# First token group of a projection stage, tile by tile: statistics, normalisation, transposes and low halves interleaved

## The diff under test

The first group (n = 0) is worked tile by tile: VectorE takes the statistics of the next tile, normalises this one and then computes the low halves of the tile before. The mean, variance and 1/sqrt are computed for each tile by itself. The transposes of tiles 1 and 2 go to the four banks of the products (ps_qk), which the first group doesn't yet need, so only tile 3 waits for a bank (until tile 0's low halves are done). GpSimd starts its first weight split only after all four normalisations. ScalarE moves the first tile before it makes the high part of weight block 0. The other groups keep their order.

```diff
--- before.py
+++ after.py
@@ -295,6 +295,9 @@
         eps_done = sem("eps_done")
         rstd_done = sem("rstd_done")
         xn_done = sem("xn_done")
+        aggr_first = sem("aggr_first")
+        eps_first = sem("eps_first")
+        rstd_first = sem("rstd_first")
         tr_done = sem("tr_done")
         xt_hi_done = sem("xt_hi_done")
         xt_done = sem("xt_done")
@@ -311,6 +314,10 @@
         qk_stored = [sem(f"qk_stored{i}") for i in range(2)]
         v_stored = [sem(f"v_stored{i}") for i in range(2)]
 
+        def turn_bank(n, t, half):
+
+            return ps_qk[(t - 1) * 2 + half] if n == 0 and 0 < t < TPG - 1 else ps_t[half]
+
         def x_tile(n, t):
             return x[bass.ds((n * TPG + t) * P, P), :]
 
@@ -352,16 +359,34 @@
             dve.wait_ge(aggr_done, n + 1)
             dve.tensor_scalar(var_eps, mean_var[:, :, 1], EPS, None, ALU.add).then_inc(eps_done, 1)
 
+        def first_stats(dve, t):
+            dve.wait_ge(x_in[t], 16)
+            for half in range(2):
+                last = dve.bn_stats(stats[:, t, half, :], xin[:, t, half * 512:(half + 1) * 512])
+            last.then_inc(stats_done, 1)
+            dve.wait_ge(stats_done, t + 1)
+            dve.sem_inc(passed, 1)
+            dve.bn_aggr(mean_var[:, t, :], stats[:, t].rearrange("p a b -> p (a b)")).then_inc(aggr_first, 1)
+            dve.wait_ge(aggr_first, t + 1)
+            dve.tensor_scalar(var_eps[:, t:t + 1], mean_var[:, t, 1:2], EPS, None, ALU.add).then_inc(eps_first, 1)
+
+        def first_rstd(pool, t):
+            if t == 0:
+                pool.wait_ge(rstd_done, 1)
+            pool.wait_ge(eps_first, t + 1)
+            pool.tensor_tensor(rstd[:, t:t + 1], var_eps[:, t:t + 1], minus_half[:, t:t + 1], ALU.pow
+                               ).then_inc(rstd_first, 1)
+
         def normalise(dve, n, t):
-            if t == 0:
+            if n == 0:
+                dve.wait_ge(rstd_first, t + 1)
+            elif t == 0:
                 dve.wait_ge(rstd_done, n + 2)
             dve.tensor_scalar(xin[:, t, :], xin[:, t, :], mean_var[:, t, 0:1], rstd[:, t:t + 1],
                               ALU.subtract, ALU.mult).then_inc(xn_done, 1)
 
         def group_rstd(pool, n):
             pool.wait_ge(eps_done, n + 1)
-            if isinstance(n, int) and n == 0:
-                pool.wait_ge(rstd_done, 1)
             pool.tensor_tensor(rstd, var_eps, minus_half, ALU.pow).then_inc(rstd_done, 1)
 
 
@@ -479,7 +504,10 @@
         def _(pool):
             pool.sem_inc(sin_done, CREDIT)
             pool.memset(minus_half, -0.5).then_inc(rstd_done, 1)
-            group_rstd(pool, 0)
+            for t in range(TPG):
+                first_rstd(pool, t)
+            pool.sem_inc(rstd_done, 1)
+            pool.wait_ge(xn_done, TPG)
             for i in POOL_SPLITS:
                 split_low(pool, i, pool_split)
             def body(n, j, last):
@@ -507,15 +535,16 @@
                 for half in range(2):
                     act.wait_ge(tr_done, (n * TPG + t) * 2 + half + 1)
                     act.activation(xt_hi[buf][:, half * 4:half * 4 + 4, t * P:(t + 1) * P],
-                                   ps_t[half][:].rearrange("p (k s) -> p k s", k=4),
+                                   turn_bank(n, t, half)[:].rearrange("p (k s) -> p k s", k=4),
                                    ACT.Copy).then_inc(xt_hi_done, 1)
 
             def split_high(i):
                 act.wait_ge(weights_in[i], 16)
                 act.activation(blocks[i][1], stage[i], ACT.Copy).then_inc(w_hi_done, 1)
 
+            move(0, 0, 0)
             split_high(0)
-            for t in range(TPG):
+            for t in range(1, TPG):
                 move(0, t, 0)
             for i in range(1, len(blocks)):
                 split_high(i)
@@ -562,14 +591,19 @@
                 for half in range(2):
                     dve.wait_ge(xt_hi_done, (n * TPG + t) * 2 + half + 1)
                     at = (slice(None), slice(half * 4, half * 4 + 4), slice(t * P, (t + 1) * P))
-                    dve.tensor_tensor(xt_lo[buf][at], ps_t[half][:].rearrange("p (k s) -> p k s", k=4),
+                    dve.tensor_tensor(xt_lo[buf][at], turn_bank(n, t, half)[:].rearrange("p (k s) -> p k s", k=4),
                                       xt_hi[buf][at].bitcast(F32), ALU.subtract).then_inc(xt_done, 1)
 
-            group_stats(dve, 0)
+            first_stats(dve, 0)
             for t in range(TPG):
+                if t + 1 < TPG:
+                    first_stats(dve, t + 1)
                 normalise(dve, 0, t)
-            for t in range(TPG):
-                xt_low(0, t, 0)
+                if t >= 1:
+                    xt_low(0, t - 1, 0)
+            dve.sem_inc(aggr_done, 1)
+            dve.sem_inc(eps_done, 1)
+            xt_low(0, TPG - 1, 0)
             for i in DVE_SPLITS:
                 split_low(dve, i, dve_split)
             dve.wait_ge(consts_in, 32)
@@ -646,10 +680,11 @@
                 pe.wait_ge(xn_done, n * TPG + t + 1)
                 for half in range(2):
 
-                    pe.wait_ge(xt_done, (n * TPG + t - 1) * 2 + half + 1 + CREDIT)
+                    if n > 0 or t == TPG - 1:
+                        pe.wait_ge(xt_done, (n * TPG + t - 1 if n > 0 else 0) * 2 + half + 1 + CREDIT)
                     for c in range(4):
                         k = half * 4 + c
-                        last = pe.transpose(ps_t[half][:, c * P:(c + 1) * P],
+                        last = pe.transpose(turn_bank(n, t, half)[:, c * P:(c + 1) * P],
                                             xin[:, t, k * P:(k + 1) * P], idn[:])
                     last.then_inc(tr_done, 1)
```

## The computation

```python
def _layernorm(x, axis=-1, eps=1e-05):
    m = jnp.mean(x, axis=axis, keepdims=True)
    v = jnp.var(x, axis=axis, keepdims=True)
    return (x - m) / jnp.sqrt(v + eps)
...
x = L0_attn_hidden_states                          # (2, 2048, 1024)
qkv = jnp.einsum('bsh,oh->bso', _layernorm(x), w_qkv) + b_qkv
# then rope, block-sparse causal attention, the dense product, norm, add,
# and the feed-forward part (base weight, router, top 2 of 8 low-rank experts), norm, add
```

## The kernel as it stood

| what | value |
|---|---|
| median of three runs | 3116.89 us (3116.46 to 3119.44) |
| the profiled execution: its own time | 3118.96 us |
| the profiled execution: span of the trace | 3117.3 us |
| TensorE busy (matmuls) | 3046.2 us, 98% |
| VectorE busy | 2030.2 us, 65% |
| ScalarE busy | 1332.5 us, 43% |
| GpSimd busy | 1720.1 us, 55% |
| mean granted TensorE clock | 0.989 |

### Its profile

One profiled execution on the slowest core, in us unless ns is written; L12 is line 12 of the kernel. 1 busy time (PEld: TensorE's weight loads), 2 busy tenths in 40 slices (PEclk: granted clock), 3 DMA queues, 4 the chain that ended last, 5 costly groups with the idle time before them and its releaser, 6 DMA issues. The chain is left out here.

```text
span 3117.3 us, 51111 instructions
## 1 busy us (share of the span) xinstructions
PE 3046.2 (98%) x18752; PEld 2170.1 (70%) x18752; DVE 2030.2 (65%) x4935; ACT 1332.5 (43%) x2535; POOL 1720.1 (55%) x1042
## 2 busy tenths in 40 slices
PE   6999999999999999999999999999989999999997
PEld 5888888755555555555555555555589999999997
DVE  7767776676666666666666666676256655555554
ACT  3222222256666666666666666666511111111111
POOL 2222222268888887888888888888722222222221
PEclk9999999999999999999999999999999999999998
DMA  5333333413213222232212321322253333222321
GB/s 178 120 119 115 127 122 107 132 43 92 59 39 80 69 72 54 57 78 73 64 46 63 92 59 46 79 66 68 75 160 85 85 81 82 82 81 82 81 82 41
DMA packets 214042, 259.94 MB, mean 83 GB/s; under 512 B 48160, under 2 KB 131616, under 8 KB 213792
## 3 DMA queue, kind: packets, MB, share of 16 engines
q1 hardware_dynamic: 213792, 256.68, 29.0%
HBM read 165.85 MB, written 90.24 MB: 82 GB/s over the span
## 5 line engine op out<-in xcount | busy, mean ns | idle before, releaser
L1297 ACT ACTIVATE probs<-ps_s 128x512 f32<-128x512 f32 (+2 forms) x1856 | 946.9, 577 | 507.6 <-PE ps_s L1379 473.0
L1238 POOL TENSOR_TENSOR total<-total,probs 128x2048 f32<-128x2048 f32 (+6 forms) x288 | 811.3, 2817 | 27.5 <-POOL total L1238 2.8
L1379 PE MATMUL ps_s<-qp,kp 97*128 97x512 f32 (+3 forms) x2368 | 760.7, 365 | 4.4 <-DMA qp<-max_row 2.1
L1379 PEld LDWEIGHTS ps_s<-qp,kp 97*128 97x128 f32 x2368 | 428.1, 191 | 283.4 <-ACT probs L1297 145.4
L235 DVE CUSTOM_DVE_ANT_0 masked<-ps_d,mask_diag 128x512 bf16<-128x512 f32 (+3 forms) x667 | 422.0, 638 | 171.4 <-PE ps_d L142 170.7
L1399 PE MATMUL ps_o<-probs,v_a 128*32 128x512 f32 (+7 forms) x4736 | 474.9, 493 | 8.0 <-POOL probs L1206 6.4
L142 PE MATMUL ps_d<-kp,qp 96*128 96x512 f32 (+3 forms) x1178 | 461.7, 395 | 1.9
L239 DVE TENSOR_REDUCE part_max<-ps_d 128x1 f32<-128x512 f32 (+2 forms) x511 | 318.8, 624 | 153.7 <-PE ps_d L142 151.3
L1593 POOL TENSOR_TENSOR single<-single 128x1 f32<-128x1 f32 x96 | 53.0, 552 | 549.9 <-DVE single L1676 549.9
L497 POOL TENSOR_TENSOR swapped<-swapped,cos_sin 128x512 f32<-128x512 f32 x80 | 126.9, 1586 | 352.8 <-DVE swapped L601 352.8
L1206 POOL TENSOR_SCALAR_AFFINE_SELECT probs<-probs 128x512 f32<-128x512 f32 x256 | 161.5, 637 | 233.6 <-ACT probs L1297 233.6
(11 more groups left out here) (158 smaller groups left out, 5318.9 us busy)
## 6 DMA issues: line engine op xcount, KB each, us to landing
qp<-q_hi SPq DMA_DIRECT2D x128, 256.0 KB, 3.9
xin<-x_dram SPq DMA_DIRECT2D x32, 512.0 KB, 4.1
q_hi<-hi SPq DMA_DIRECT2D x64, 256.0 KB, 2.0
q_lo<-lo SPq DMA_DIRECT2D x64, 256.0 KB, 2.3
qp<-q_lo SPq DMA_DIRECT2D x64, 256.0 KB, 4.5
o_all<-o_sb SPq DMA_DIRECT2D x64, 256.0 KB, 2.7
ctx_t<-o_all SPq DMA_DIRECT2D x32, 512.0 KB, 6.4
inv<-inv_sums SPq DMA_DIRECT2D x128, 128.0 KB, 6.1
```

Of the source, the lines that this page charges most:

```text
L1238: pool.tensor_tensor(into, into, probs[gs % 4][:, :, at:at + end - start], ALU.add).then_inc(added, 1)
L1297: act.activation(probs[gs % 4][:, h, cols], ps_s[tile % 3][:, cols], ACT.Exp).then_inc(exp_done, 1)
L1379: mm = pe.matmul(ps_s[tile % 3][:, at:at + end - start], kp[w // UPB % 2][0:3 * HD + 1, key * P:(key + 1) * P], qp[w % 4][0:3 * HD + 1, h, ...
```

## On the chip

Change in run time: -0.25%.

The changed kernel takes 3111.0 us (median of 12 runs, 3109.53 to 3112.74); the kernel before, in 12 runs beside it, takes 3118.32 us (3115.75 to 3119.86). The ratio is 0.9975, with a 95% interval of 0.9967 to 0.9983: 7.3 us less. The profiled execution took 3112.63 us with a span of 3110.9 us.

A forecast was written before the change was run, and what follows sets the result against it. From the second group on TensorE bounds the projection, so VectorE's arrival at that group's first normalisation, about 7.5 us earlier, sets the gain: 3116.9 - 7.5 = 3109.4 us, range 3105.5 to 3113.0.

The forecast's parts named there:

- GpSimd's first weight split had stretched a normalisation, worth about 4 us: First group on VectorE: one normalisation took 4987 ns against a median of 803; moving the split behind them saves about 4 us.
- The order by tiles fills the waits: First group on VectorE: low halves, none begun before 19.31 us, fill the waits for transposes and GpSimd's power; no separate size.
- Normalisations done near 17.2, low halves near 20.6, first product at 22.2 us, released by GpSimd's split: First group: VectorE's work replayed from 5.33 us; GpSimd's split from 17.3 to about 22 releases TensorE's first product, before 28.66.
- GpSimd's second split from 25.6, VectorE's last splits done near 35.5 us: Weight splits before the second group: ScalarE free some 8 us earlier; GpSimd's start moves from 33.36, VectorE's end from 43.0.
- The late load of the fifth block (block 4) does no harm: Weight loading: the load starts at 22 instead of 18.87 us, but its split waits for GpSimd's anyway.
- TensorE's wait of 3.75 us shrinks to under 3: TensorE's wait for the second group's first normalisation, which was to come about 7.5 us earlier.
- The slow products behind that wait: TensorE's products after its wait for the second group's normalisation; the prediction's sum has no term for them.
- The strongest way to the other side: the split would stretch the last low halves: Opening: stretched low halves and later fifth block leave VectorE's splits in place; 3118 us or a little more; slower had 0.03.

## Afterwards

### Why the prediction was right

The main cause of the measured 7.3 us is that VectorE came to the second group's first normalisation 7.37 us earlier (at 42.23 instead of 49.60 us): the transposes that wait for it start at 44.04 instead of 51.41 us, and the first v product and the first attention product are 7.4 us earlier too. The path to it runs over three engines. ScalarE comes free for the high part of weight block 1 at 20.09 instead of 27.78 us; VectorE splits blocks 1 and v, until 26.61 us (34.22 before); GpSimd's second split ends 4.5 us after that in both, and VectorE's last split 4.35 us after GpSimd's, at 35.44 instead of 43.06 us.

The time of TensorE's first product is not the cause. With TensorE held back by 2.2 us ahead of its first product, and nothing else changed, those transposes stayed (44.10 us), the first v product came 2.73 us earlier than in the changed kernel, and the total was 0.9961 of the kernel before, with an interval of 0.9949 to 0.9974: nothing was lost. With 2.29 us of work added to VectorE behind the first product's start, that product stayed and the transposes moved by 2.46 us. The same hold on TensorE in the kernel before moved the first product by 3.46 us and those transposes by 0.02 (with the 0.72 us by which that execution began later taken off).

Step by step (a slow product is one of the matmuls that follow each other at 0.43 us and not at 0.23):

- **GpSimd's first weight split had stretched a normalisation, worth about 4 us.** Right. With that split made to wait for the four normalisations in the kernel before, and nothing else changed, these took 2.98 instead of 7.16 us and the second group's transposes came 3.91 us earlier (4.18 if the 0.27 us by which that whole execution began later are taken off). With the same wait taken out of the changed kernel, the fourth normalisation took 4.32 instead of 0.80 us and the transposes came 3.61 us later.
- **The order by tiles fills the waits.** Right. The changed kernel without the wait for the normalisations, so with the new order and the four banks alone, had those transposes at 47.65 us, 3.76 us ahead of before. 3.91 and 3.76 sum to 7.67 by the stamps as they are, against 7.37 for the whole, and to 8.0 with the later starts of the two executions (0.27 and 0.05 us) taken off: the parts overlap by 0.3 to 0.6 us. Of the order's share the four banks made 1.40 us (with two banks the transposes start at 45.44 us). What the powers for one tile each and ScalarE's new order are worth by themselves was not measured.
- **Normalisations done near 17.2, low halves near 20.6, first product at 22.2 us, released by GpSimd's split.** Measured: 17.64, 20.92 and 22.35 us, the split ending at 22.25. The times were right, the sum behind them was not: 4.8 us of statistics, 1.6 of small steps, 3.2 of normalisations, 5.4 of low halves and two waits near 1 us, from 5.33 us on, make 22.3 and not 20.6 us. The mis-sized term is the waits: those at the end were 0.16 and 0.38 us. So the 20.6 came close in part by luck.
- **GpSimd's second split from 25.6, VectorE's last splits done near 35.5 us.** Measured: 25.67 and 35.44. That GpSimd's split took 5.42 us, as 5.36 before, is part of it: it ended 4.48 us after VectorE's v split (26.61 to 31.09 us).
- **The late load of the fifth block (block 4) does no harm.** Right for the end: ScalarE waited 1.98 us for it and VectorE's split of it began at 29.52 us, but that split ended at 33.23, 2.14 us behind the end of GpSimd's, as it had before (40.86, 2.14 behind 38.72).
- **TensorE's wait of 3.75 us shrinks to under 3.** This missed: it was 3.38 us. TensorE came out of its slow products sooner, 3.7 us after the first product's start instead of 4.9 before, and stood ready at 40.7 us; and VectorE took 0.25 us more from the statistics to the normalisation. The first of the two varies: in the trace with the work added to VectorE, where the program is the same up to 33 us, 13 slow products stood there and not 8, and TensorE was ready at 41.70 us. The miss cost nothing by itself, because VectorE decides when that wait ends.
- **The slow products behind that wait.** The prediction put no change there, without giving a reason, and in the changed kernel there was none: 10 before, 10 after. That was luck in part. In the kernel before with GpSimd's split moved alone, a wait of 3.20 us was followed by 3 slow products, and its first v product was 5.14 us earlier where its transposes were 3.91 us earlier.
- **The strongest way to the other side: the split would stretch the last low halves.** It did not. The low halves that began under it took 0.69 us each, as others did.

The predicted 3109.4 us is 1.6 us under the measured 3111.0, and the kernel before measured 1.4 us higher beside it (3118.32) than when the sum was made (3116.89). The predicted difference of 7.5 us agrees with the one measured, 7.3, whose interval reaches from 5.3 to 10.3 us.

What stays open is how the rest of the kernel adds to a total. Between the first attention product and the end the eight traces differ by up to 5.6 us with the same program there, also within one set of runs. The changed kernel without the wait for the normalisations had an opening 3.6 us slower than the changed kernel's and yet a total of 0.9976 of the kernel before, where 0.9989 was expected and lies outside its interval (0.9966 to 0.9985). In its trace that rest took 4.0 us less than in the changed kernel's; 1.7 of these lie in the last stretch and go with the set in which a kernel was traced, and the other 2.3 are not explained. So the shares of the parts are shown for the opening, in the traces, and not in the totals.

### What to carry to other kernels

Look for the instruction that is many times its own median (0.8 against 4.99 us here) and for what runs on GpSimd beside it: one wait that moved a GpSimd operation by about 1.3 us was worth 3.9 us on VectorE. Where an engine waits twice in a row and the later wait is for another engine that does not depend on it, only the later wait's end counts: with 3.38 us of later wait, the first product could start 2.2 us later and nothing was lost. And in this kernel a gap on TensorE was cheaper ahead of its first product than in the middle. Slow products stand behind the first product's start anyway, 8 of them with that product at 22.35 and 8 at 24.53 us, while the second gap brought 10 more at 3.38 us and none at 1.20. With TensorE started late, two kernels came to the first v product 2.7 and 2.8 us sooner; in the totals, gains of that size are not clear of noise (0.9961 against 0.9975 with overlapping intervals, and 0.9997 with an interval up to 1.0006).

### What the hardware showed that was not expected

**The clock behind a gap.** TensorE's second gap, in the middle of the products, was followed by these counts of slow products, one trace each: 3.20 us of gap 3, 3.38 us 10, 3.75 us 10, 3.94 us 9, 4.00 us 9, 4.80 us 8, 1.20 and 0.95 us none. That a gap near 1 us brings none was expected and came in two kernels. What decides between 3 and 10 is not shown: the count does not grow with the gap, and the trace with 3 differs in one more thing, as its fast products ahead of the gap were 0.233 us apart and not 0.229. From the second group's transposes to the first v product it takes 6.45 and 6.44 us with no slow products, 8.04 with 3, and 9.24 in the changed kernel with 10. The windows of the changed kernel and of the one with the late first product show the two levels (columns: stretch in us, its length, TensorE busy and count, granted clock, share of DMA, GB/s; 0.50 of full speed is 1.2 GHz, 1.00 is 2.4 GHz):

```profile
40.00:44.00 4.00, 0.66 (x3) 0.90 0.01 2
44.00:48.00 4.00, 3.96 (x14) 0.50 0.00 0
48.00:52.00 4.00, 4.00 (x15) 0.74 0.35 131
```

```profile
40.00:44.00 4.00, 2.89 (x13) 1.00 0.01 2
44.00:48.00 4.00, 3.90 (x21) 1.00 0.00 0
48.00:52.00 4.00, 4.00 (x25) 1.00 0.35 131
```

The first is the changed kernel, the second the one with the late product: behind a gap of 3.38 us the granted clock is 0.50 over the whole of the second stretch, behind one of 1.20 us it stays at 1.00. Behind the first product's start this column is no guide: in seven of the eight traces it shows 1.00 beside products 0.43 us apart (8 of them from 24 to 27 us in the kernel with the added work on VectorE), so there the pace is read from the spacing. By the Trainium skill, "TensorE: Matmul & The Clock Gate", Part 1, the array's default is the throttled clock and activity releases it, and the same kernel can show different counts of slow matmuls from run to run. Two traces here agree with that: the changed kernel and the one with the added work, the same program up to 33 us, have 8 and 13 slow products behind first products at 22.35 and 22.32 us.

**What GpSimd stretches.** A normalisation (one SBUF source) that began under GpSimd's split waited it out: 4.32 us, ending 0.55 us behind it, and 4.99 us before. A low half (one source in PSUM, one in SBUF) under such a split in the changed kernel took its usual 0.69 us. A weight split of VectorE (two SBUF sources) that began under GpSimd's, at 29.52 us in the changed kernel, took 3.72 us and ended 2.14 us behind it. The other way round GpSimd is the one that takes longer: VectorE's split of the v block, begun at 24.33 us ahead of GpSimd's second split, took 2.28 us, while GpSimd's, begun 0.94 us before that ended, took 5.42 us instead of 4.53. By the Trainium skill, "SBUF — State Buffer", Who interferes with whom, VectorE and GpSimd share one pair of SBUF ports, which whoever comes first holds for a whole instruction, and VectorE needs it with two SBUF inputs or in a two-port mode, which a tensor_scalar can enter; all four measurements agree with it.

**What a power costs on one column.** GpSimd's power took 1.02 us for 128x4 in the kernel before. In the changed one the first power for 128x1 took 0.55 us and the other three 1.05 us each. All three began 0.16 us after a normalisation of another tile on VectorE and ended 0.4 us behind its end; the first began beside the statistics. So the 1.05 us do not show what one column costs: part of that time was probably a wait for the normalisation's end, which no run here separates. No normalisation of the first group waited for a power in the changed kernel, where the first had waited 1.14 us for it before.
